# Local-attention layers: the MLP's value half and output move behind the next turn's key projection, and VectorE's turn begins with the copy of the outputs

### Which function is being tuned?

```python
def attn_layer(x, Wqkv, qs, ksc, Wo):
    q, k, v = jnp.split(x @ Wqkv, 3, -1)              # 16 heads x 64
    q = l2norm(q) * qs
    k = l2norm(k) * ksc
    q = q * cos * scale + rotate_half(q) * sin * scale
    k = k * cos * inv + rotate_half(k) * sin * inv
    out = local_attention(q, k, v)                    # own window of 32 and the one before
    return out @ Wo

def ffn_layer(x, g, bln, W1, b1, W2, b2):
    xn = (x - mu) / jnp.sqrt(var + 1e-05) * g + bln
    a, gate = jnp.split(xn @ W1 + b1, 2, -1)
    return a * jax.nn.gelu(gate, approximate=False) @ W2 + b2

for i in range(DEPTH):
    x = attn_layer(shift_tokens(x), ...) + x
    x = ffn_layer(shift_tokens(x), ...) + x
```

### Which lines change?

On TensorE `other` and `output` go from the end of turn i to turn i+1, behind the key projection; the mean and the spread go behind the transposition of k, and the gate behind the query projection. On ScalarE the square of the layer norm goes behind the copy of v. On VectorE the sum of the query squares, `product` and `stream` go from the end of a turn into the next one, behind the copy of the outputs; the layer norm's centring and scaling go behind the maxima; and the rotation of q goes ahead of the softmax sums. The loop's bounds move by one turn, since a layer's last steps now fall into it. No operation changes.

```diff
@@ -1051,8 +1051,8 @@
                     def _(sp):
                         pass
 
-                BEFORE = range(-4, 7)
-                TURNS = range(7, 23)
+                BEFORE = range(-4, 8)
+                TURNS = range(8, 24)
 
                 def tiles_to(final):
 
@@ -1092,7 +1092,7 @@
                             def next_weights(i):
                                 if final or turns is BEFORE:
                                     return
-                                if i == 7:
+                                if i == 8:
                                     sp.wait_ge(*done("tables_done", 6))
                                     load_scales(sp, L + 1)
                                 elif i == 11:
@@ -1334,20 +1334,20 @@
 
                             for i in turns:
                                 project_qk(i + 3, 1)
-                                ln_mean(i)
-                                ln_spread(i)
+                                other(i - 1)
+                                output(i - 1)
                                 transpose_q(i + 2)
                                 score(i + 1)
                                 transpose_k(i + 2)
+                                ln_mean(i)
+                                ln_spread(i)
                                 project_v(i + 2)
-                                gate(i)
                                 transpose_p(i)
                                 project_qk(i + 4, 0)
+                                gate(i)
                                 project(i)
                                 ln_variance(i)
                                 weigh(i)
-                                other(i)
-                                output(i)
 
                         for x in range(2):
                             last = nc.tensor.matmul(ps[:, 4 + x, :], identb[:], lmask[:, 0, :].unsqueeze(1).to_broadcast([P, 8, 2 * WIN]), start=True, stop=True)
@@ -1474,9 +1474,9 @@
                                 place_mask(i + 1)
                                 square_qk(i + 3, 1)
                                 place_q(i + 2)
-                                ln_square(i)
                                 place_k(i + 2)
                                 place_v(i + 2)
+                                ln_square(i)
                                 exponentials(i + 1)
                                 place_p(i)
                                 square_qk(i + 4, 0)
@@ -1675,19 +1675,19 @@
 
                             for i in turns:
                                 take_weighed(i - 1)
+                                sum_qk(i + 3, 0)
+                                rotate_qk(i + 3, 1)
+                                product(i - 1)
+                                stream(i - 1)
+                                subtract_maxima(i + 1)
                                 ln_centre(i)
                                 ln_scale(i)
-                                rotate_qk(i + 3, 1)
-                                subtract_maxima(i + 1)
                                 sum_qk(i + 3, 1)
+                                rotate_qk(i + 4, 0)
                                 sums(i + 1)
-                                rotate_qk(i + 4, 0)
                                 reciprocal_norms(i + 3)
                                 ln_factors(i)
                                 take_projected(i)
-                                sum_qk(i + 4, 0)
-                                product(i)
-                                stream(i)
 
                         program(0, BEFORE, False)
                         with dve.Fori(0, DEPTH - 1) as L:
```

### Where does the old version spend its time?

How to read it: one execution, slowest core, us unless ns; L and a number is a source line. 1 busy time by engine, 2 the same in 40 slices (tenths; PEclk the granted TensorE clock), 3 DMA queues, 4 the chain that set the end, 5 groups by cost and what they waited for, 6 DMA issues and landing times. The chain is left out here.

```text
span 5249.7 us, 164537 instructions
## 1 busy us (share of the span) xinstructions
PE 4577.8 (87%) x71292; PEld 2647.3 (50%) x71292; DVE 3638.7 (69%) x5228; ACT 3233.7 (62%) x4275; POOL 2203.1 (42%) x1271
## 2 busy tenths in 40 slices
PE   6999999778889889998998599689889888888997
PEld 2433334345555555555555234355555555555554
DVE  4877777267777777777776286477777777777773
ACT  1766656356666676666666156366766666676663
POOL 1111100055555565555654110265555555555551
PEclk6999999799999999999999689799999999999998
DMA  3212110012222222222222220122222222222221
GB/s 76 43 39 41 35 21 3 32 50 60 73 63 70 67 71 62 66 70 61 71 65 54 42 44 2 46 66 71 63 64 67 61 72 65 70 65 69 66 62 33
DMA packets 199210, 291.83 MB, mean 56 GB/s; under 512 B 53252, under 2 KB 75008, under 8 KB 197888
## 3 DMA queue, kind: packets, MB, share of 16 engines
q1 hardware_dynamic: 196744, 277.86, 21.2%
q10 hardware_dynamic: 1728, 3.15, 0.4%
HBM read 65.11 MB, written 13.63 MB: 15 GB/s over the span
## 5 line engine op out<-in xcount | busy, mean ns | idle before, releaser
L1147 PE MATMUL ps<-l_wqk,l_xa 128*128 128x512 f32 x1536 | 813.5, 656 | 83.3 <-DVE l_rs L1565 46.1
L1522 POOL TENSOR_TENSOR l_pn<-l_pe,l_rl 128x1024 f32<-128x1024 f32 x192 | 365.3, 1903 | 912.7 <-DVE l_rl L1603 912.7
L691 DVE TENSOR_REDUCE a_pm<-ps 128x1 f32<-128x512 f32 (+3 forms) x912 | 567.0, 658 | 213.5 <-PE ps L585 210.1
L789 ACT ACTIVATE a_pt<-ps 128x512 f32<-128x512 f32 x864 | 482.5, 600 | 329.2 <-PE ps L591 323.6
L1383 ACT ACTIVATE ps<-l_lmask 128x1024 f32<-128x1024 bf16 x192 | 197.4, 1028 | 544.3 <-DVE l_ot L1612 544.3
L1302 PE MATMUL ps<-l_lnx,l_w 128*128 128x512 f32 (+1 forms) x576 | 338.9, 672 | 219.8 <-ACT l_gl L1470 206.9
L1601 DVE TENSOR_REDUCE l_lsum<-l_pe 128x16 f32<-128x1024 f32 x192 | 234.2, 1220 | 404.9 <-ACT l_pe L1429 404.9
L1147 PEld LDWEIGHTS ps<-l_wqk,l_xa 128*128 128x128 f32 x1536 | 300.4, 207 | 424.5 <-issue 335.5
L1513 POOL TENSOR_TENSOR l_qkn<-l_rc,l_rn 128x1024 f32<-128x1024 f32 x192 | 386.1, 2011 | 279.4 <-DVE l_rn L1583 279.4
L1565 DVE TENSOR_TENSOR l_rs<-ps,l_tab 128x512 f32<-128x512 f32 x768 | 490.9, 681 | 0.0
L1505 POOL TENSOR_TENSOR l_rc<-l_rc,l_rs 128x1024 f32<-128x1024 f32 x192 | 453.9, 2364 | 41.5 <-DVE l_rs L1565 41.5
(11 more groups left out here) (223 smaller groups left out, 9144.7 us busy)
## 6 DMA issues: line engine op xcount, KB each, us to landing
l_vw<-l_vrow SPq DMA_DIRECT2D x1152, 128.0 KB
l_vw<-l_vrow SPq DMA_DIRECT2D x768, 64.0 KB
l_wqk<-in_lWqkv SPq DMA_DIRECT2D x24, 512.0 KB, 4.0
scratch<-a_parts SPq DMA_DIRECT2D x12, 768.0 KB, 4.8
a_qs<-scratch SPq DMA_DIRECT2D x72, 128.0 KB
a_ks<-scratch SPq DMA_DIRECT2D x60, 128.0 KB
l_wv<-in_lWv SPq DMA_DIRECT2D x12, 512.0 KB, 3.3
l_wo<-in_lWo SPq DMA_DIRECT2D x12, 512.0 KB, 4.7
```

The costliest lines, as they stand in the source:

```text
L691: nc.vector.tensor_reduce(to, src, AX.X, ALU.max).then_inc(s1_free, 1)
L789: nc.scalar.activation(pt[:, K % 3, n - GROUPS[k][0], :], ps[:, 3 + N2 % 3, :], ACT.Exp).then_inc(s2_free, 1)
L1147: last = nc.tensor.matmul(ps[:, x, :], xa[:, u, o:o + P], wqk[:, a * INNER + x * CH:a * INNER + (x + 1) * CH], start=True, stop=True)
L1522: nc.gpsimd.tensor_tensor(pn[:, :, :], pe_[:, :, :], rl[:].unsqueeze(2).to_broadcast([P, LH, 2 * WIN]), ALU.mult).then_inc(N["p_done"], 1)
```

### What were the times without the change?

| what | value |
|---|---|
| median of three runs | 5273.71 us |
| profiled execution: time, span | 5251.49 us, 5249.7 us |
| busy: TensorE, VectorE, ScalarE, GpSimd | 4577.8, 3638.7, 3233.7, 2203.1 us |
| TensorE clock granted, mean | 0.933 |
| four turns, q transposition to q transposition (1716.45 to 1791.72) | 75.27 us |
| TensorE idle ahead of the MLP's matmuls, released by the gelu | 206.9 us |
| GpSimd idle ahead of the normalising, released by the reciprocal of the sums | 912.7 us |

### What happened to the run time?

Run time went up by 6.7%.

The changed kernel takes 5618.8 us (median of four runs, 5587.41 to 5628.53) against 5260.99 us for the kernel before on the same chip: a ratio of 1.0671, 95% interval 1.0613 to 1.0728. It is slower by about 358 us; the prediction was 5400 us (5270 to 5490).

A forecast was written before the change was run, and what follows sets the result against it. TensorE was taken to set the pace, not alone; a closed ring would stretch four turns from 75.27 to 78.1 us, adding about 135 us to 5270 over 48 periods. Forecast 5400 us, range 5270 to 5490.

The forecast's parts named there:

- The ring through GpSimd's order: GpSimd normalises before scaling q, now behind late sums: q ready about 7.9 us after the rotation began, about 5 before.
- The gain of the moves of the MLP and the copy: Gelu wait (206.9 us) hidden behind the key projection, output copy, mask and key square about 1 us earlier: 100 to 200 us.
- the stretch from the transposition of q to the value projection: On TensorE: 4.48 us less about 0.6 of waits; 1.0 longer where the MLP's mean or spread stands in it.
- The ring's length: Rotation to next rotation through GpSimd and TensorE: about 19.0 us a turn, 78.1 us over four turns, against 75.27.
- the way from the value projection to the next rotation: Last part of the ring: 7.35 us, and 0.6 more where the square follows the value copy.
- the turn before: Kernel before the change: four turns take 75.27 us, 18.8 each, the base the new ring was compared with.
- the 0.5 us taken off for latencies: Taken from the four-turn sum of 78.6 us for latencies perhaps counted twice, leaving 78.1 us.

### Why the prediction had the direction right and the size wrong

The main cause of the loss is one swap in VectorE's list: the query rotation ahead of the softmax sums. It closes a ring (rotation, sums, GpSimd's normalising, its scaling of q, TensorE's transposition of q, value projection, ScalarE's list from the copy of v to the square, next rotation) that then sets the length of a turn, 20.48 us instead of 18.68. Undoing the swap in the changed kernel gave 5157.58 us, 461 us less than the 5618.8 of the change; making it alone in the kernel before cost 285 us (5550.24 us).

- *The ring through GpSimd's order: right.* It was forecast that q would be ready 7.9 us after the rotation starts instead of about 5; it was 7.85 (mean), 5.20 before. (The parts listed for it come to 7.73; the forecast took about 7.9.) With GpSimd scaling q ahead of the normalising, and the reciprocal norms ahead of the sums, 5298.25 us were measured: 320 of the 461 us came back though the sums stayed late.
- *The gain of the moves of the MLP and the copy, 100 to 200 us alone: right, at its lower end.* The wait for the gelu fell from 206.9 to 6.3 us, and with the sums put back ahead of the rotation the change was 2.2% faster than the kernel before, 107 us.
- *The step that failed: the stretch from the transposition of q to the value projection, put at 3.9 us (4.4 on average with the mean or spread in it).* It was 5.08 us on average, and as it lies in the ring it is paid in full. A turn at the full clock, without pauses and without the mean or the spread, does it in 3.34 us. But the ring makes TensorE stand still just ahead of it (382.0 us in all, 2.0 a turn), and behind this gap the granted clock often fell: in 91 of 192 turns some of the stretch ran at the lower level (16 before), and in 47 of 189 the transposition of k took over 1.5 us instead of 1.09. With eight further matmuls in that gap (four in the turn of the MLP's output, where the gap is shorter) and the ring unchanged, the kernel took 5472.65 us, 146 less; the stretch was 4.40 us, and 1 transposition of k was slow instead of 47. Up to 45 of the 146 us are pauses in the scores that the profile puts down to issue and not to the clock (72.9 us in the changed kernel, 28.2 with the gap filled, 20.5 before). The Trainium skill, "TensorE: Matmul & The Clock Gate", section "What's actually happening", says that the throttled state is the default and activity releases it; the trace agrees, in that with the gap filled the mean granted clock of the layers was 0.98 instead of 0.94.
- *The ring's length with the clock of before, 78.1 us for four turns: nearly right, in part by luck.* With TensorE kept busy ahead of the transposition of q, four mean turns were 4 x 19.74 = 79.0 us. In them TensorE waited 62.3 us in all (6.8 before) for the stream on VectorE, where the MLP's spread now stands ahead of the value projection: 1.3 us in every four turns that were not forecast. Against that, the way from the value projection to the next rotation was 7.16 us, where 7.5 were forecast on average. The sum itself was rounded down as well: its terms 7.9, 3.88 and 7.35 come to 19.13, not to about 19.0.
- *A smaller miss: the turn before was read from one stretch of four turns (75.27 us).* The mean over the layers is 4 x 18.68 = 74.7 us; the start value was about 0.55 us too high for four turns, about 27 us over the 48 times that the four turns recur.

The sum, by these terms: four turns after, 4 x 20.48 = 81.9 us, less 74.7, times 48, is 346 us, of the measured 358. Forecast were (78.1 - 75.27) x 48, about 135 us. Of the missing 210 us or so the stretch is about 130 (0.7 us in each of 192 turns) and the start value 27. The rest is what is left of terms that partly cancel: the transposition of q began 0.30 us after q was ready and not at once (58 us), the rounding and the 0.5 us taken off for latencies (about 49), and the other way the shorter way from the value projection to the next rotation (7.25 us, 48) and the slightly earlier q (10).

What stays open: why some of the equal gaps of 2.5 us are followed by a fallen clock and others are not; what the pauses in the scores are; and the 141 us between late sums with GpSimd's order mended (5298.25 us) and sums first (5157.58 us). For the last, the trace of the former names the mask behind the later copy of the outputs (56.3 us) and the stream ahead of the spread (62.2 us against 6.8), but no run moved either alone.

### What carries over to other kernels?

When a step is moved within one engine's list, follow what the steps that it now delays feed on *other* engines with fixed lists: the sums had slack for their own consumer, but GpSimd's next step in order, the scaling of q, had none behind it. Add up the ring that such a move closes, all the way to its own start in the next turn, and compare it with the turn; whatever exceeds it is paid every turn. If the ring makes TensorE wait, price some of the steps right behind the wait at the lower clock; here it was met there in 91 of 192 turns.

### What did the runs show of the hardware that was not expected?

The same gap of 2.50 us, after stretches with the same TensorE work (2.83 and 2.78 us busy), was followed once by a granted clock of 0.61 and once by 1.00.

VectorE's product of identity and reciprocal deviations (L1639) took 0.69 us before (median of 48) and 2.03 us after. In the changed kernel it falls into GpSimd's normalising; the two engines' timelines of the changed kernel:

```profile
1821.68 1.86 DVE L1639 TENSOR_TENSOR l_lns<-ident,l_rdev 128x512 f32<-128x512 f32 x1
...
1821.10 1.90 POOL L1522 TENSOR_TENSOR l_pn<-l_pe,l_rl 128x1024 f32<-128x1024 f32 x1 [13.18 <-DVE l_rl L1603]
1822.95 2.35 POOL L1513 TENSOR_TENSOR l_qkn<-l_rc,l_rn 128x1024 f32<-128x1024 f32 x1
```

It ends 0.5 us after the normalising, and GpSimd's scaling of q behind that takes 2.35 us instead of the 1.90 that it takes in other turns. The Trainium skill, "SBUF — State Buffer", section "SBUF: two separate sides", says that a VectorE operation with two SBUF inputs and a GpSimd operation that reads SBUF take turns at a shared port pair, whole instruction by whole instruction; the numbers agree, since each waits about as long as the other still runs. Moving a step in time can so make another instruction three times as long without changing it.
